# A decoder layer on one core: keys issued between mask tiles, the output projection within the last head pair, flag and clamps ahead of the cross-attention

### Which function is being tuned?

```python
x   (4, 256, 128)    ctx (4, 1601, 128)    mask (4, 1, 256, 1601)
x = x + self_attention(layernorm(x))      # qkv, dots, softmax, attn @ v, output projection + bias
x = x + cross_attention(layernorm(x), ctx, ctx, mask)   # softmax(q k^T + mask) v, wo, bias, relu
x = x + experts(layernorm(x))             # top 2 of 8: (z Wg) silu * (z Wl), z = x1 * x2
```

### What was edited?

- The four key loads are issued one at a time, behind the mask tiles 1 to 4, and no longer all ahead of tile 1.
- The last two probes on ScalarE and the reduction on VectorE (`mask_any`) stand within the last head pair. GpSimd reduces the flag and clamps batch 0's mask tiles ahead of its wait for the projection.
- The output projection has three parts, tiles 0 and 1, 2 to 5, 6 and 7. The first stands on TensorE behind batch 2's transposes in the last head pair, the second behind its last batch, the third behind batch 0's query transposes. The parts write to `out_home`, and those transposes to `pair[0]`.
- VectorE does the last batch's `make_o` within the first part's norm. `qnat_0` moves to the end of its region, where `ones` stood, and its writers wait for `ones_loaded`.
- TensorE no longer waits for `x1_made` ahead of the flag. The norms behind are numbered one higher.

```diff
@@ -34,7 +34,7 @@
 MAGIC = 1.5 * 2.0 ** 23
 
 
-OUT_TILES = ((0, S // 128), (S // 128, NT))
+OUT_TILES = ((0, S // 128), (S // 128, NT - S // 128), (NT - S // 128, NT))
 
 
 FFN_TILES = ((0, NT - S // 128), (NT - S // 128, NT))
@@ -269,9 +269,11 @@
         cnat = cut(region_p, 2 * D).rearrange("p (t d) -> p t d", t=2)
         cT = cut(region_p, S)
         xo2 = cut(region_p, 2 * D).rearrange("p (t d) -> p t d", t=2)
-        qnat_0 = cut(region_p, 2 * HP * 64).bitcast(BF16).rearrange("p (t h r) -> p t h r", t=2, h=HP)
         qstack_2 = cut(region_p, HP * S // 2).bitcast(BF16).rearrange("p (h q) -> p h q", h=HP)
         assert at <= 8 * S2
+        at = 8 * S2 - 1024
+        assert 2 * HP * 64 == 1024
+        qnat_0 = cut(region_p, 2 * HP * 64).bitcast(BF16).rearrange("p (t h r) -> p t h r", t=2, h=HP)
         ones = region_p[:, 8 * S2 - 1024:8 * S2].bitcast(BF16)[0:SROWS - SHIFT, 0:S2]
         masks = (mask_sb, mask_odd)
         v_heads = (v_aug, v_odd)
@@ -297,6 +299,8 @@
 
         pair = [stack.enter_context(nc.psum_tensor(f"pair{i}", [128, 1024], F32)) for i in range(4)]
         st_bank = (pair[2][:, 0:512], pair[2][:, 512:1024], pair[3][:, 0:512])
+
+        out_home = (pair[2][:, 0:256], pair[2][:, 512:1024], pair[3][:, 0:256])
 
         def qkv_home(hp, c):
 
@@ -539,11 +543,10 @@
             move_values(v_nat, v_aug, v_moved)
             pool.wait_ge(v_moved, 2)
 
-            def keys_load(b):
-
-                for a in range(2):
-                    pool.dma_start(kstack[64 * a:64 * a + KROWS, b % 2, :, :],
-                                   kimg[b, 64 * a:64 * a + KROWS, :, :]).then_inc(keys_loaded[b % 2], 16)
+            def keys_load(b, a):
+
+                pool.dma_start(kstack[64 * a:64 * a + KROWS, b % 2, :, :],
+                               kimg[b, 64 * a:64 * a + KROWS, :, :]).then_inc(keys_loaded[b % 2], 16)
 
             def probe_load(u, slot):
                 pool.dma_start(mask_sb[:, slot, :], mask_tiles[u // 2, u % 2]).then_inc(probe_loaded[slot], 16)
@@ -552,11 +555,11 @@
             probe_load(NT - 1, 1)
             for k in range(2):
                 pool.wait_ge(kimg_written[k], 448)
-            keys_load(0)
-            keys_load(1)
             for u in range(1, NT - 1):
                 pool.wait_ge(probe_made, u)
                 probe_load(u, 0)
+                if u <= 2 * 2:
+                    keys_load(*divmod(u - 1, 2))
             def mask_load(b):
 
                 for t in range(2):
@@ -564,10 +567,8 @@
 
             pool.wait_ge(probe_made, NT)
             mask_load(0)
-            pool.wait_ge(o_made, B * HP)
+            pool.wait_ge(ones_loaded, 64)
             pool.memset(qnat_0.rearrange("p t h (a r) -> p (t h) a r", a=2)[:, :, :, KROWS:64], 0.0).then_inc(qpads_made, 1)
-            pool.wait_ge(proj_mm, 2)
-            pool.memset(qnat_123.rearrange("p t h (a r) -> p (t h) a r", a=2)[:, :, :, KROWS:64], 0.0).then_inc(qpads_made, 1)
             pool.wait_ge(any_made, 1)
             pool.partition_all_reduce(mask_flag[:, :], mask_any[:, :], 128, RMAX).then_inc(flag_made, 1)
 
@@ -592,7 +593,9 @@
 
             for t in range(2):
                 mask_clamp(0, t)
-            pool.wait_ge(xn_made, 3)
+            pool.wait_ge(proj_mm, len(OUT_TILES))
+            pool.memset(qnat_123.rearrange("p t h (a r) -> p (t h) a r", a=2)[:, :, :, KROWS:64], 0.0).then_inc(qpads_made, 1)
+            pool.wait_ge(xn_made, 1 + len(OUT_TILES))
             xn_later = xn[:, 2:NT, :].rearrange("p t (h a d) -> p (t h) a d", a=2, d=XD)
             qn_later = qnat_123.rearrange("p t h (a r) -> p (t h) a r", a=2)
 
@@ -609,7 +612,7 @@
             pool.tensor_copy(rows_of(6), rows_of(1)).then_inc(qnat_made[1], 1)
             pool.tensor_copy(rows_of(2), xn_later).then_inc(qnat_made[1], 1)
             split_maxima(0)
-            pool.wait_ge(x1_made, 2)
+            pool.wait_ge(x1_made, len(OUT_TILES))
             mask_load(1)
             pool.memset(v_odd, 1.0).then_inc(v_odd_set, 1)
             pool.wait_ge(v_odd_set, 1)
@@ -619,7 +622,8 @@
                 b, g = divmod(s, HG)
                 if 1 <= b < B - 1 and g == 0:
                     pool.wait_ge(st_mm, event_of(2 * KT * HG * b - 1) + 1)
-                    keys_load(b + 1)
+                    for a in range(2):
+                        keys_load(b + 1, a)
                     mask_load(b + 1)
                 if b + 1 < B and g in (1, 2):
                     mask_clamp(b + 1, g - 1)
@@ -764,9 +768,22 @@
                     attn_transposes(hp, b)
                     if first and b:
                         ctx_transposes(b, (2, 2))
+                    if last and b == 2:
+                        project_out(0)
+
+            def project_out(c):
+
+                first, end = OUT_TILES[c]
+                pe.wait_ge(o_made, B * (HP - 1) + end // 2)
+                for i, t in enumerate(range(first, end)):
+                    for n in range(HP):
+                        last = pe.matmul(out_home[c][:, i * 128:(i + 1) * 128], oT[:, n, t * 128:(t + 1) * 128],
+                                         wpT[:, n, :], start=(n == 0), stop=(n == HP - 1))
+                last.then_inc(proj_mm, 1)
 
             repeat(pe, HP, head_pair)
             attn_values(HP - 1, B - 1)
+            project_out(1)
 
             def queries_T(b, home):
                 if b == 0:
@@ -783,16 +800,8 @@
                                             qnat_0[:, t, h, :] if b == 0 else qnat_123[:, 2 * (b - 1) + t, h, :], identb[:, :])
                 last.then_inc(q_T, 1)
 
-            pe.wait_ge(o_made, B * HP)
-            for c, tiles in enumerate(OUT_TILES):
-                for i, t in enumerate(range(*tiles)):
-                    if c and t == NT - 1:
-                        queries_T(0, pair[2])
-                    for n in range(HP):
-                        last = pe.matmul(pair[1 - c][:, i * 128:(i + 1) * 128], oT[:, n, t * 128:(t + 1) * 128],
-                                         wpT[:, n, :], start=(n == 0), stop=(n == HP - 1))
-                last.then_inc(proj_mm, 1)
-
+            queries_T(0, pair[0])
+            project_out(2)
 
             def burst(bank):
 
@@ -935,9 +944,8 @@
                             finish_tiles(b, piece, pair[SLOT["finish", b, piece] % 2])
                     if e == X2_AT + 4:
                         pe.wait_ge(slot_done, SLOT["maxima", GROUPS - 1] + 1)
-                        xn_transposes(4, pair[0], FFN_TILES[0])
-
-            pe.wait_ge(x1_made, 2)
+                        xn_transposes(5, pair[0], FFN_TILES[0])
+
             pe.wait_ge(flag_made, 1)
             flag = pe.value_load(mask_flag[0:1, :].bitcast(U32))
             with pe.If(flag == 0):
@@ -982,7 +990,7 @@
             finish_tiles(B - 1, 1, pair[3][:, 0:256])
             finish_tiles(B - 1, 2, pair[3][:, 256:512])
             up(0, 1, 0, 0, 0)
-            xn_transposes(5, pair[2], FFN_TILES[1])
+            xn_transposes(6, pair[2], FFN_TILES[1])
             pe.wait_ge(xnT_made, 3)
             for t in range(NT):
                 last = pe.matmul(pair[3][:, t * NE:(t + 1) * NE], xnT[:, t * 128:(t + 1) * 128], wgate[:, :],
@@ -1113,18 +1121,20 @@
                         round_qkv(hp + 1, b)
                     if first and b:
                         ctx_move(b, (2, 2))
+                    if last and b == 0:
+                        mask_probe(HP - 1, 1)
+                    if last and b == 2:
+                        mask_probe(HP - 2, 0)
                 if not first and not last:
                     mask_probe(hp - 1, 0)
 
             repeat(act, HP, head_pair)
             attn_move(HP - 1, B - 1)
-            mask_probe(HP - 2, 0)
-            mask_probe(HP - 1, 1)
             def queries_move(b):
                 if b == 2:
                     act.wait_ge(ones_loaded, 64)
                 act.wait_ge(q_T, b + 1)
-                home = pair[2 + (b + 1) % 2 if b else 2]
+                home = pair[2 + (b + 1) % 2 if b else 0]
                 act.activation(qstack[b], home[:, :].bitcast(BF16).rearrange("p (h q) -> p h q", h=HP), ACT.Copy).then_inc(qstack_made, 1)
 
             def rows_of(p):
@@ -1139,6 +1149,7 @@
             act.activation(rows_of(6), rows_of(1), ACT.Copy).then_inc(qnat_made[0], 1)
             queries_move(0)
             std_of(3, OUT_TILES[1])
+            std_of(4, OUT_TILES[2])
             for b in range(1, B):
                 queries_move(b)
 
@@ -1168,7 +1179,7 @@
                     if e == event_of(2 * KT * (s + 1) - 1) + 1:
                         group_move(s)
                 if e == X2_AT:
-                    std_of(4, FFN_TILES[0])
+                    std_of(5, FFN_TILES[0])
                 if e == X2_AT + 6:
                     xn_move(2, xnT[:, 0:128 * FFN_TILES[0][1]], pair[0][:, 0:128 * FFN_TILES[0][1]])
 
@@ -1192,7 +1203,7 @@
             group_move(GROUPS - 1)
             act.wait_ge(mclamp_made, 2 * B)
```

(29 more changed lines are left out.)

### Where does the old version spend its time?

The page is one execution under the profiler, slowest core; times in us unless marked ns, Lnnn a source line. Parts: engine busy times, 40 slices in busy tenths (PEclk is TensorE's granted clock), DMA queues, the critical chain, the costliest instruction groups (busy, mean ns, idle before and its releaser), DMA issues.

```text
span 862.0 us, 13508 instructions
## 1 busy us (share of the span) xinstructions
PE 694.7 (81%) x5026; PEld 340.9 (40%) x5026; DVE 525.2 (61%) x863; ACT 452.5 (52%) x765; POOL 132.6 (15%) x167
## 2 busy tenths in 40 slices
PE   4754684488877538989899889989879999999996
PEld 3443353255545403333333323333235445445544
DVE  3575885388895574888788888888114233333323
ACT  3633483588884106777687677768842221212221
POOL 5155610000000081321240141000000000000000
PEclk8886798699998857999999999999888999999999
DMA  6323659311112002010710520001100110111100
GB/s 191 134 71 112 212 183 203 115 47 54 46 38 77 1 0 77 2 41 19 193 40 2 126 87 2 2 1 45 45 2 1 43 43 13 31 43 43 43 1 24
DMA packets 30647, 52.83 MB, mean 61 GB/s; under 512 B 3838, under 2 KB 23882, under 8 KB 30148
## 3 DMA queue, kind: packets, MB, share of 16 engines
q0 software_dynamic: 3424, 26.23, 11.3%
q1 hardware_dynamic: 27172, 25.89, 9.6%
HBM read 39.71 MB, written 12.00 MB: 60 GB/s over the span
## 4 chain that ended last, share of the span: by engine, by line
PE 55%; DVE 17%; issue 7%; ACT 7%; DMA 7%; SPq 4%; POOL 2%; ACTq 0%; DVEq 0%; POOLq 0%
PE pair L964 13%; PE pair L886 11%; DVE smax L1361 7%; PE pair L861 6%; PE pair L817 5%; PE pair L955 5%; DVE region_p L1273 4%; DMA mask_sb<-in_mask_Bx1xSxS_ff 4%; PE pair L973 4%; SPq L450 3%; ACT region_p L1156 2%; PE pair L690 2%; PE pair L726 2%; DVE region_p L1243 2%; PE pair L792 2%
## 5 line engine op out<-in xcount | busy, mean ns | idle before, releaser
L1361 DVE TENSOR_REDUCE smax<-pair 128x2 f32<-128x1024 f32 x192 | 225.4, 1220 | 52.2 <-PE pair L817 52.0
L1156 ACT ACTIVATE region_p<-pair 128x1024 f32<-128x1024 f32 (+3 forms) x277 | 217.7, 812 | 63.6 <-PE pair L861 58.0
L964 PE MATMUL pair<-region_p,region_g 128*128 128x512 f32 x256 | 118.8, 607 | 2.8 <-DVE region_p L1424 2.6
L1189 ACT ACTIVATE region_p<-pair,bias_T 128x512 f32<-128x512 f32 x32 | 22.0, 687 | 122.8 <-PE pair L964 122.8
L1424 DVE SCALAR_TENSOR_TENSOR region_p<-pair,bias_T,region_p 128x512 f32<-128x512 f32 x32 | 24.0, 751 | 98.2 <-ACT region_p L1189 98.2
L726 PE MATMUL pair<-ident,region_p 128*128 128x128 f32 x256 | 38.2, 297 | 46.0 <-DVE region_p L1276 46.0
L1243 DVE SCALAR_TENSOR_TENSOR region_p<-region_p 128x1024 int16<-128x1024 int16 (+1 forms) x56 | 67.1, 1220 | 10.0 <-ACT region_p L1064 7.4
L964 PEld LDWEIGHTS pair<-region_p,region_g 128*128 128x128 f32 x256 | 46.8, 193 | 62.7 <-issue 55.3
L886 PE MATMUL pair<-region_p 128*32 128x256 f32 (+1 forms) x832 | 67.7, 399 | 0.5 <-ACT region_p L1163 0.4
L886 PE MATMUL pair<-region_p,v_aug 128*32 128x256 f32 (+1 forms) x832 | 66.5, 391 | 0.4 <-ACT region_p L1163 0.4
L817 PE MATMUL pair<-region_k,qstack 56*128 56x512 bf16 (+1 forms) x256 | 44.7, 369 | 22.4 <-DVE smax L1361 13.2
(11 more groups left out here) (172 smaller groups left out, 900.9 us busy)
## 6 DMA issues: line engine op xcount, KB each, us to landing
kimg<-region_k SPq DMA_DIRECT2D x56, 200.1 KB
region_k<-kimg POOLq DMA_DIRECT2D x8, 1400.9 KB, 17.4
mask_sb<-in_mask_Bx1xSxS_ff POOLq DMA_DIRECT2D x12, 800.5 KB, 5.6
region_p<-in_mask_Bx1xSxS_ff POOLq DMA_DIRECT2D x4, 800.5 KB, 13.3
region_g<-in_L_ffn_W SPq DMA_DIRECT2D x24, 128.0 KB, 2.2
region_g<-in_L_ffn_Wg SPq DMA_DIRECT2D x8, 256.0 KB, 2.9
region_g<-in_L_ffn_Wl SPq DMA_DIRECT2D x8, 256.0 KB, 3.0
wnat<-in_L_attn_w_qkv SPq DMA_DIRECT2D x8, 192.0 KB, 4.7
```

The source lines that it names most:

```text
L964: last = pe.matmul(pair[2][:, n * 512:(n + 1) * 512], w[:, u, f, half * 128:(half + 1) * 128], zed[:, c, f, :], start=(f == 0), stop=(f == 1))
L1156: act.activation(pT[0:rows, first // 3 % 2, k:k + size], home[0:rows, 0:size], ACT.Exp).then_inc(expt_made, 1)
L1361: dve.tensor_reduce(units[:, :, c // 3, c % 3], both, AX.X, ALU.max).then_inc(slot_done, 1)
```

### What were the times without the change?

| what | value |
|---|---|
| median of 3 runs | 863.67 us |
| profiled execution, span in the trace | 863.95 us, 862.0 us |
| busy in the span: PE, VectorE (DVE), ScalarE (ACT), GpSimd (POOL) | 81%, 61%, 52%, 15% |
| chain that ended last: PE, DVE, ACT, DMA, SyncE's queue, POOL | 55%, 17%, 7%, 7%, 4%, 2% |
| DMA mask_sb (the mask tiles) in that chain | 4% of the span |
| from 100 to 165 us: all DMA traffic | 198 GB/s |
| from 100 to 165 us: key load, 1400.9 KB, median from issue to landing | 20.4 us |
| from 100 to 165 us: mask tile, 800.5 KB, median from issue to landing | 10.9 us |
| one head pair of the loop in the chain (ACT wT at 207.30 and at 229.42 us) | 22.1 us |
| busy from 290 to 333 us (43 us): PE, DVE, POOL | 17.53, 30.33, 22.58 us |
| granted clock of PE from 290 to 333 us | 0.58 of full speed |

### What was expected?

Two waits on the chain that ends last, at the second mask probe and at the entry to the cross-attention, were taken to bound the kernel: 863.7 - 21.5 - 12.5 = 829.7 us. Predicted: 829.5 us, 821 to 838.

### What happened to the run time?

The edit saved 3.9% of the run time.

The changed kernel took 831.19 us (median of 4 runs, 830.18 to 840.56) beside 864.78 us for the kernel before; the ratio is 0.9613, interval 0.9564 to 0.9663. In a later set of 6 runs on another chip it was 0.9591 (0.9538 to 0.9645).

What follows compares the result with a forecast made beforehand.

Steps and rivals of the forecast that it cites:

- the second term: Entry to the cross-attention: TensorE's chunk of 328.13 us comes at about 316, 12 us earlier; the sum subtracts 12.5.
- The mask tile behind the keys: Self-attention, second mask probe: ScalarE's wait for a tile queued behind four key loads goes, 21 us, perhaps 22.
- the 32.48 us of the tile's load: GpSimd's queue in the self-attention: the mask tile's load, said to take 32.48 us from the last key image's landing.
- the strongest way against it: Later probes: each waits 9 us behind a slow key load in four head pairs, 36 us, giving about 866; slower 0.02.
- The entry: Start of the cross-attention: with flag and clamps done earlier, VectorE's idle time after 317.46 us shrinks to about 4 us.
- a delay that was put too large: Last two batches on PE: a quarter of the projection, 4 us, delays them about 3 us; with two probes 3 to 4.
- a short norm: Before the chunk maxima: the last two tiles' norm ends near 291.5 us; reductions start there rather than at 298.43.
- The idle time for the query transposes: VectorE at the entry to the cross-attention: waiting only for PE's query transposes, about 4 us.

### Why was the prediction right, and where its terms were off?

The change took 33.6 us off (864.78 to 831.19 us) because it removed two separate waits of the chain that ended last: 22.1 us at a mask probe within the self-attention, and 10.1 us at the entry to the cross-attention. The prediction named both and summed 21.5 + 12.5 us to 829.7 us; 831.2 us were measured. (It derives 12 us for the second term and subtracts 12.5.)

Times below are counted from a mark that all traces have: ScalarE copies the query, key and value weights (`wT`) eight times, once for each head pair, and "the last copy" is the eighth. "The chunk maxima" are VectorE's reductions of score chunks; behind the pair of chunks with number 16 it waits until TensorE has transposed the queries of batches 1 to 3, and then the maxima resume.

**The mask tile behind the keys: right.** The prediction said that ScalarE's wait at the second probe is the tile's load queued behind four key loads, and that it goes when the tile is issued first. From the 4th to the 8th weight copy the time fell from 110.59 to 88.49 us, 22.1 us. With the key loads alone moved, the kernel took 0.9727 of the time before and the entry stayed as it was; with all of the change but this, the wait came back with 25.5 us and the ratio was 0.9883. One reading was off without effect: the 32.48 us of the tile's load count from its issue at 127.09 us, not from the last key image's landing, 2.6 us earlier. They fit the queue: by the 198 GB/s of that stretch four key loads of 1.4 MB and the tile of 0.8 MB need an estimated 32 us. Whether a queue of its own for the tile would have done the same was not tried.

**No later probe waited: the strongest way against it did not come.** It needed each later tile to land later than a head pair after its issue. The key loads landed in 12.4 us at the median when issued one by one, the mask tiles in 4.4 to 11.7 us, and the probes followed each other at 22.1 us, one head pair.

**The entry: right in kind, 2 us too large, by two errors that partly cancel.** The prediction put VectorE's first chunk maxima at 62.1 us after the last copy (291.5 us in the trace before) and TensorE's chunk pair behind the query transposes at 86.6 us; measured were 65.0 and 88.6, against 69.0 and 98.7 before. That it came within 2 us is partly luck.

The first error is a delay that was put too large. A quarter of the projection was moved ahead of the last two batches of the self-attention; the prediction let it delay them by 3 to 4 us, and 0.8 us were measured (end of the last batch's values at 43.36 us after the last copy, before 42.52). TensorE's timeline before, 266 to 272 us, held the reason:

```profile
266.08 1.97 PE L737 MATMUL pair<-region_p 128*64 128x256 f32 x8 [1.11 <-ACT region_p L1086]
267.99 1.73 PE L726 MATMUL pair<-ident,region_p 128*128 128x128 f32 x8
270.83 1.08 PE L737 MATMUL pair<-region_p 128*64 128x256 f32 x8 [1.11 <-ACT region_p L1086]
```

The values and transposes of the first two rows ran at a granted clock of 0.58 of full speed (266 to 270 us), mostly at 1.2 GHz, after 1.14 us of work in the 3 us before. With the projection between they took 1.08 and 1.09 us at a clock of 1.00, the full 2.4 GHz; with all of the projection put behind the last batch again they took 1.81 and 1.97 us at 0.56. So of the 3.7 us of projection put in, 1.5 came back in the work behind it and 1.1 fell into TensorE's idle time ahead of the first row; what is left, about 1 us, is the delay.

The second error is a collision that the prediction lacked. The projection's end and a short norm were to set the start of the maxima. They did not: VectorE's truncation of four tiles took 3.80 us and an addition of four columns 2.78 us, both while GpSimd clamped the mask tiles, 5.7 us more than the 0.69 and 0.17 us that they take without. With the clamps moved behind GpSimd's split of the later queries these two fell to that, the maxima began at 59.7 us and the ratio went from 0.9613 to 0.9547. The prediction moved the clamps off GpSimd's path and did not ask what VectorE would be doing under them. Before the change they had run under the chunk maxima and cost VectorE nothing: twelve reductions took 13.67 us with the clamps beside them and 13.66 without.

The Trainium skill says this outright, in "SBUF — State Buffer", section "Who interferes with whom": a VectorE instruction with two SBUF inputs needs port access that a GpSimd instruction reading SBUF uses as well, a `tensor_scalar` can enter a two-port mode that does so too, and the loser waits for the whole instruction, while `tensor_reduce` does not contend on this chip. The trace agrees: the truncation, which reads one SBUF tile as both of its inputs, ended at 266.36 us and the addition at 271.22 us, the two clamps at 266.81 and 271.20 us, and the reductions kept their time. Whether the addition ran in such a mode is not in a trace.

**What in the entry did it.** With the flag's reduction and the clamps put back behind the projection the kernel took 839.8 us and the maxima resumed at 96.6 us after the last copy instead of 89.0 (99.1 before the change): 7.6 of the 10.1 us are theirs. With the first part of the projection put behind the last batch again, the maxima began 2.2 us and resumed 1.8 us later while the clamps still ran under the norm; with the clamps out of the norm's way they began 3.8 us later. These are readings of one trace each. The idle time for the query transposes, put at 4 us, was 4.9 us.

**What belongs to neither.** Single traces differ by some 4 us at the start and by some 7 us behind the entry, with the same code; in the two profiled runs, before and after, these differences (+3.9 and -4.0 us) happened to cancel. At the start it is the same collision: VectorE's norm step took 3.34 us in the profiled run before and 6.52 us in the one after, under GpSimd's first cast and subtraction; with GpSimd made to wait for the norm it took 2.14 us. From the resumed maxima to the end 533.5 us were measured before, 526.1 with only the key loads moved, and 529.5 and 533.3 in two traces of the changed kernel. This difference goes with TensorE's granted clock: in that stretch TensorE was busy for 484.1 us before and 476.8 with only the key loads moved, and the clock was 0.83 against 1.00 of full speed in its first 20 us and 0.83 against 0.91 from 280 to 340 us into it. Why the same code was granted a different clock is open.

### What carries over to other kernels?

A load that a consumer waits for goes ahead of bulk loads in its queue when the bulk is needed much later: four key loads of 1.4 MB cost 22 us for one 0.8 MB tile. When work of GpSimd is moved into a gap, look at what VectorE does under it: under reductions of PSUM 8.5 us of clamps cost nothing, under a norm in SBUF 5.7 us. And price work that is put ahead of thinly spread matmuls with the idle time that it fills and with the clock of the rows behind it: 3.7 us of projection cost 0.8 us.

### What did the runs show of the hardware that was not expected?

GpSimd's reduction over the partitions does 0.38 us of work but costs some 13 to 16 us of its queue: 8.19 us without work ahead of it and 7.18 us behind it in the changed kernel, 5.65 and 6.97 us before. With a one-column operation behind it that gap was 6.99 us and stood ahead of this operation; the clamps behind came without one. Each gap begins with two `MODIFY_POOL_CONFIG` instructions that the kernel does not write out: at 246.7 and 255.3 us in the changed kernel, at 290.7 and 296.8 us before.

The Trainium skill, "GPSIMD Engine Reference", section "Instruction dispatch", gives about 6 us for loading code at the first call of a newly loaded kernel; that these gaps are such loads is likely, but no run here shows it.
